# Head parts, propagation, in-degrees and attention steps of a graph network on one core

### Which function is being tuned?

```python
# L0: sum over edges
agg = segment_sum(x[src], dst);  x = ln(x + agg @ W_rel.T + b_rel + x @ W_root.T)
# L1: self-loops added, deg = in-degree + 1
norm = rsqrt(deg)[src] * rsqrt(deg)[dst]
x = ln(x + relu(segment_sum((x @ W)[src] * norm, dst) + b))
# L2: three times, on edges with src != dst, s = 1/sqrt(out-degree)
h = h + relu(segment_sum((s * (h @ W.T + b))[src], dst) * s[dst]);  x = ln(x + h)
# L3: attention with 8 heads of 16 features, then a feed-forward layer
q, k, v = x @ Wq, x @ Wk, x @ Wv
e = (k[src] * q[dst]).sum(-1) / sqrt(128);  m = segment_max(e, dst)
a = exp(e - m[dst]) / segment_sum(exp(e - m[dst]), dst)
x = ln(feed_forward(ln(segment_sum(v[src] * a, dst) + x)))
```

### What does the change do?

Queries and keys parts stay in SBUF and go to their rows in 96 transfers of 16 partitions, one semaphore for each head, keys first; the score maxima wait for one head at a time. The head weights are loaded with the others, and the loads run in the first aggregation, which waits for `x` in fifths. The three propagation layers and the end of that layer are one block; a layer's bias is added by VectorE to the projected rows, and its output is taken bank by bank. The in-degree sums stand between the products of the first combination; the self-loops of the second layer are added to the counts by VectorE. Of the out-degree sums ScalarE takes two fifths. In attention VectorE multiplies two steps in one instruction, in place of ScalarE's output, TensorE reads the query from `queries` without GpSimd's copy, and two tiles make one turn of the loop.

```diff
-    parts_dram = nc.dram_tensor("head_parts", (2, 3, D, N), BF16).ap()
...
-            load_graph_weights(nc, x, x_t, shapes, w_rel_t, w_root_t, b_rel, w_gcn, b_gcn, w_prop_t, b_prop,
-                               node, feat, eye, ones, ones16, real, w_a, w_b, w_c, w_p, b_a, b_p, b_c)
             aggregated = graph.enter_context(nc.psum_tensor("aggregated", [128, 4096], F32))
 
-            aggregate(nc, "l0", dense, pick, aggregated, node=node, spill=(counts_dram, spilled))
-            combine_l0(nc, aggregated, feat, node, w_a, w_b, b_a, ones, stats)
+            rows_in = sems(graph, nc, *[f"x_in{k}" for k in range(TURNS)])
+            weights_in, bias_in = sems(graph, nc, "weights_in", "bias_in")
+            graph_loads = [(eye[:, :], shapes[:, C_EYE:C_EYE + 128]), (feat[:, :], x_t), (w_a[:, :], w_rel_t),
+                           (w_b[:, :], w_root_t), (w_c[:, :], w_gcn),
+                           (b_c[:, :], b_gcn.unsqueeze(0).broadcast_to([TP, D]))]
+            for layer in range(3):
+                graph_loads += [(w_p[:, layer, :], w_prop_t[layer]),
+                                (b_p[:, layer, :], b_prop[layer].unsqueeze(0).broadcast_to([TP, D])),
+                                (w_heads[:, layer, :], (wq, wk, wv)[layer])]
+            aggregate(nc, "l0", dense, pick, aggregated, node=node,
+                      loads=(x, rows_in, b_rel, b_a, bias_in, graph_loads, real, shapes, weights_in, ones, ones16),
+                      spill=(counts_dram, spilled))
+            combine_l0(nc, dense, aggregated, feat, node, w_a, w_b, stats, in_degree, ones, ones16, real, gcn_scale, eye16,
+                       spilled)
             normalise(nc, "n0", node, stats, rstd)
-            in_degrees(nc, dense, aggregated, in_degree, ones, ones16, real, gcn_scale)
-
-            aggregate(nc, "l1", dense, pick, aggregated, node=node, scale=gcn_scale, own=eye16,
+            aggregate(nc, "l1", dense, pick, aggregated, node=node, scale=gcn_scale,
...
-            scale_row = node
             ready_to_propagate(nc, dense, node, node_dram, out_degree, loops, more_degree, differ, real, eye16,
-                               prop_scale, scale_dram, scale_row, scales_out, spilled)
-            for layer in range(3):
-                aggregate(nc, f"p{layer}", dense, pick, aggregated, scale=prop_scale,
-                          project=(feat, w_p[:, layer, :], b_p[:, layer, :], ones))
-                add_propagated(nc, f"r{layer}", aggregated, scale_row, feat, scales_out)
-            to_nodes_and_add(nc, feat, node, node_dram, nodes_kept, eye, stats, places)
+                               prop_scale, scale_dram, spilled, stored)
+            propagate(nc, dense, pick, aggregated, feat, node, node_dram, w_p, b_p, prop_scale, scale_dram, stored,
+                      scales_out, nodes_kept, eye, stats, places)
...
-            project_heads(nc, node, eye, wq, wk, wv, parts_dram, queries, keys, values, zeros)
             with ExitStack() as most:
                 maxima = most.enter_context(nc.sbuf_tensor("maxima", [TP, TILES, HEADS], F32))
-                score_maxima(nc, counts_dram, queries, keys, maxima, eye)
+                column = most.enter_context(nc.sbuf_tensor("sm_column", [TP, 2, TILES, TP], F16))
+                column_in = sems(most, nc, "sm_column_in0", "sm_column_in1")
+                head_in = sems(most, nc, *[f"head{h}_in" for h in range(HEADS)])
+                with ExitStack() as parts_kept:
+                    parts = parts_kept.enter_context(nc.sbuf_tensor("parts", [D, 2, 3, N], BF16))
+                    project_heads(nc, node, mixed, eye, w_heads, counts_dram, parts, queries, keys, values, zeros, column,
+                                  column_in, head_in)
+                    score_maxima(nc, counts_dram, parts, queries, keys, maxima, mixed, eye, column, column_in, head_in)
...
+                per = TILES // TURNS
+                for k in range(TURNS):
+                    sp.dma_start(node[:, k * per * D:(k + 1) * per * D].rearrange("p (t d) -> p t d", d=D),
+                                 x[k * per * TP:(k + 1) * per * TP, :].rearrange("(t p) d -> p t d", p=TP)
+                                 ).then_inc(rows_in[k], 16)
+                sp.dma_start(b_a[:, :], b_rel.unsqueeze(0).broadcast_to([TP, D])).then_inc(bias_in, 16)
+                for to, of in graph_loads:
+                    sp.dma_start(to, of).then_inc(weights_in, 16)
...
+            def sum_over(j):
+                if j:
+                    act.wait_ge(row_summed, j)
+                act.activation(summed_over[:, :], dense[:, j * N:j * N + HALF], ACT.Copy,
+                               accum_out=out_degree[:, 0, j:j + 1]).then_inc(row_summed, 1)
...
-                dve.tensor_reduce(out_degree[:, j:j + 1], dense[:, j * N:(j + 1) * N], AX_X, ALU.add)
+                dve.tensor_reduce(out_degree[:, 1, j:j + 1], dense[:, j * N + HALF:(j + 1) * N], AX_X, ALU.add)
...
+            def degrees(n):
+                g, j = divmod(n, TILES)
+                at, w = SUM_GROUPS[g]
+                if j == 0:
+                    pe.wait_ge(staged_set, max(FIRST, g % 3 + 2))
+                    if g >= 3:
+                        pe.wait_ge(row_set, g - 2)
+                if j == TILES // 2 and g:
+                    place(g - 1)
+                ins = matmul(pe, sums_at(g), ones16[:, :], dense[:, j * N + at:j * N + at + w], j == 0, j == LAST)
+                if j == LAST:
+                    ins.then_inc(summed, 1)
+
             for i in range(TILES):
                 pe.wait_ge(staged_set, i // 4 + 1)
                 if i >= 2:
                     pe.wait_ge(added, i - 1)
                 at = combined_at(aggregated, i)
-                matmul(pe, at, staged_tile(staged, i), w_rel[:, :], True, False)
-                matmul(pe, at, tile(feat, i, TP), w_root[:, :], False, False)
-                matmul(pe, at, ones[0:1, 0:TP], b_rel[:, :], False, True).then_inc(product, 1)
+                matmul(pe, at, staged_sums(i), w_rel[:, :], True, False)
+                matmul(pe, at, tile(feat, i, TP), w_root[:, :], False, True).then_inc(product, 1)
+                for n in range(i * PER_TILE, (i + 1) * PER_TILE):
+                    degrees(n)
+            place(GROUPS - 1)
...
+            dve.wait_ge(spilled, 16 * TILES)
+            diagonal = dense[:, 0:LAST * (N + TP)].rearrange("p (j c) -> p j c", c=N + TP)[:, :, 0:TP]
+            dve.tensor_tensor(diagonal, diagonal, eye16[:, :].unsqueeze(1).broadcast_to([TP, LAST, TP]), ALU.add)
+            corner = dense[:, LAST * (N + TP):LAST * (N + TP) + TP]
+            dve.tensor_tensor(corner, corner, eye16[:, :], ALU.add)
...
+def propagate(nc, dense, pick, aggregated, feat, node, node_dram, w_p, b_p, prop_scale, ...)
...
+        @block.sync
+        def _(sp):
             sp.wait_ge(stored, 32)
             sp.dma_start(scale_row[:, :], scale_dram.unsqueeze(0).broadcast_to([D, N])).then_inc(scales_out, 16)
-
-
-def add_propagated(nc, tag, aggregated, scale_row, feat, scales_out):
-    with ExitStack() as ctx:
...
+            def split(t):
+                layer, j = divmod(t, TILES)
+                whole, left, part = full[:, t % 2, :], rest[:, t % 2, :], parts[:, t % PARTS_KEPT, :, :]
+                before = SPLIT_STEPS * t
+                dve.wait_ge(rows_set, t + 1)
+                dve.scalar_tensor_tensor(out=whole, in0=b_p[:, layer, :], scalar=prop_scale[:, j:j + 1],
+                                         in1=rows[:, t % ROWS, :], op0=ALU.mult, op1=ALU.add).then_inc(parts_step, 1)
...
+            for layer in range(LAYERS):
+                first = layer * TILES
+                if layer == 1:
+                    dve.wait_ge(scales_out, 16)
+                if layer:
+                    of = layer - 1
+                    gain(of, 0), gain(of, 1), add(of, 0), gain(of, 2), add(of, 1), gain(of, 3), add(of, 2)
+                    split(first)
+                    gain(of, 4), add(of, 3), gain(of, 5), add(of, 4)
+                    split(first + 1)
+                    gain(of, 6), add(of, 5), add(of, 6)
+                for j in range(2 if layer else 0, TILES):
+                    split(first + j)
+                fill(layer)
...
+            def project_tile(t):
+                layer, j = divmod(t, TILES)
+                if t:
+                    pe.wait_ge(rows_set, t)
+                if layer:
+                    pe.wait_ge(added, (layer - 1) * GROUPS + j // 4 + 1)
+                matmul(pe, projection, tile(feat, j, TP), w_p[:, layer, :], True, True).then_inc(projected, 1)
+
+            def products(t):
+                layer, j = divmod(t, TILES)
+                for k in range(3):
+                    for g, (c, w) in enumerate(SUM_GROUPS):
+                        if layer and j == 0 and k == 0:
+                            pe.wait_ge(gained_set, (layer - 1) * GROUPS + g + 1)
```

(195 more changed lines are left out.)

493 lines of the change are left out of this document (217 added, 276 removed).

### Where does the old version spend its time?

The page is one execution under the profiler, slowest core; times in us unless marked ns, Lnnn a source line. Parts: engine busy times, 40 slices in busy tenths (PEclk is TensorE's granted clock), DMA queues, the critical chain, the costliest instruction groups (busy, mean ns, idle before and its releaser), DMA issues. The chain is left out here.

```text
span 3488.6 us, 65501 instructions
## 1 busy us (share of the span) xinstructions
PE 2667.4 (76%) x23581; PEld 1389.5 (40%) x23581; DVE 2603.4 (75%) x5570; ACT 1144.5 (33%) x1679; POOL 229.6 (7%) x52
## 2 busy tenths in 40 slices
PE   0115777769896989894199999999799989989963
PEld 0112443334543444442122222222266666666653
DVE  8888999941197121215099999999798999999976
ACT  0002555520111000002111111111187877878842
POOL 5002000000000000002000000000021211211100
PEclk9998999989797999996555555555599999999987
DMA  0000000056000000002900000000000000000000
GB/s 19 0 0 1 1 1 1 1 144 136 1 1 19 20 0 1 1 1 60 149 29 28 28 28 28 28 28 19 21 24 29 31 25 28 31 31 22 22 8 19
DMA packets 102359, 92.86 MB, mean 27 GB/s; under 512 B 86254, under 2 KB 91560, under 8 KB 101600
## 3 DMA queue, kind: packets, MB, share of 16 engines
q1 hardware_dynamic: 100560, 79.57, 8.1%
q10 hardware_dynamic: 1552, 9.64, 1.7%
HBM read 60.40 MB, written 28.65 MB: 26 GB/s over the span
## 5 line engine op out<-in xcount | busy, mean ns | idle before, releaser
L1667 DVE SCALAR_TENSOR_TENSOR weights<-exps,at_column 128x1024 f32<-128x1024 f32 x625 | 723.3, 1226 | 64.1 <-ACT exps L1652 48.7
L1454 DVE CUSTOM_DVE_ANT_0 lowered<-sm_psum,barred 128x800 f32<-128x800 f32 x800 | 730.9, 985 | 23.4 <-PE sm_psum L686 18.8
L686 PE MATMUL sm_psum<-keys,queries 96*128 96x512 bf16 x1600 | 659.0, 530 | 58.1 <-DVE partial L1454 33.8
L1652 ACT ACTIVATE exps<-at_psum 128x1024 f32<-128x1024 f32 x625 | 640.3, 1025 | 165.0 <-PE at_psum L686 112.7
L686 PE MATMUL at_psum<-at_query,keys 99*128 99x128 bf16 x5000 | 399.5, 225 | 53.9 <-POOL at_query L1586 53.9
L686 PE MATMUL at_psum<-weights,values 128*17 128x128 f32 x10000 | 405.7, 280 | 23.3 <-DVE weights L1667 22.9
L686 PEld LDWEIGHTS at_psum<-at_query,keys 99*128 99x128 bf16 x5000 | 292.7, 100 | 183.4 <-issue 168.9
L1431 ACT ACTIVATE barred<-sm_psum,big 128x512 bf16<-128x512 f32 (+1 forms) x175 | 111.8, 641 | 662.7 <-PE sm_psum L686 662.5
L686 PE MATMUL aggregated<-dense,p_parts 128*128 128x512 f16 (+1 forms) x1575 | 324.2, 362 | 2.0 <-DVE p_parts L866 2.0
L636 DVE TENSOR_SCALAR wide<-across,feat 128x512 f16<-128x512 f16 (+3 forms) x1432 | 323.6, 297 | 0.0
L686 PEld LDWEIGHTS sm_psum<-keys,queries 96*128 (+1 forms) x1600 | 123.6, 116 | 492.7 <-DVE partial L1454 431.8
(11 more groups left out here) (282 smaller groups left out, 2202.4 us busy)
## 6 DMA issues: line engine op xcount, KB each, us to landing
edge_counts<-dense SPq DMA_DIRECT2D x25, 800.0 KB, 9.4
sm_column<-edge_counts SPq DMA_DIRECT2D x25, 800.0 KB, 4.4
at_column<-edge_counts SPq DMA_DIRECT2D x25, 800.0 KB, 5.3
queries<-head_parts SPq DMA_DIRECT2D x6, 800.0 KB, 27.7
keys<-head_parts ACTq DMA_DIRECT2D x6, 800.0 KB, 38.7
head_parts<-parts SPq DMA_DIRECT2D x1, 2400.0 KB, 7.3
head_parts<-parts ACTq DMA_DIRECT2D x1, 2400.0 KB, 28.0
feat<-in_x_t ACTq DMA_DIRECT2D x1, 1600.0 KB
```

The source lines that it names most:

```text
L686: return pe.matmul(out, lhs_t, rhs, start=start, stop=stop, skip_group_check=True)
L1454: dve.tensor_tensor_reduce(lowered[:, n % 2, 0:w], buffer(n)[:, 0:w], barred[:, s, c * W:c * W + w], 1.0, -FMAX, ALU.subtract, ALU.max, pa ...
L1652: act.activation(exps[:, j % UN, :, :], scores_at(j), ACT.Exp, scale=SCORE_SCALE).then_inc(exp_set, 1)
L1667: dve.scalar_tensor_tensor(out=weights[:, u, :, :], in0=exps[:, u, :, :], scalar=FMAX, in1=edges, op0=ALU.min, op1=ALU.mult).then_inc(weig ...
```

### What were the times without the change?

| | us |
|---|---|
| median of 3 runs | 3508.52 (3493.64 to 3531.24) |
| the profiled execution's own time | 3490.42 |
| its span in the trace | 3488.6 |
| TensorE busy | 2667.4 (76%) |
| VectorE busy | 2603.4 (75%) |
| ScalarE busy | 1144.5 (33%) |
| GpSimd busy | 229.6 (7%) |

### What was expected?

The prediction took the kernel as a row of stages behind barriers, each with its own limit, and summed stage by stage: 199 us off 3508 gives 3310 us, with 3225 to 3405 eight times in ten.

### Faster or slower?

Faster: a run takes 4.9% less time than it did.

| | before | after |
|---|---|---|
| median, us | 3519.53 of 4 runs | 3342.81 of 4 runs (3322.83 to 3362.12) |
| ratio after to before | | 0.9507, 95% interval 0.941 to 0.9604 |
| profiled execution's own time, us | 3490.42 | 3362.12 |
| its span in the trace, us | 3488.6 | 3360.3 |

A forecast was written before the change was run, and what follows sets the result against it.

The forecast's parts named there:

- Loads: At the start, engines wait some 17 us for inputs; waiting for a fifth of one input saves 14 us.
- Combination and in-degrees: First combination and in-degrees: interleaved, TensorE hardly waits; if the clock rises to 1.0 both take about 60 us, saving 20.
- Second aggregation: The second aggregation loses 75 small products, saving 6 us.
- the store of the scales: Before propagation, the store of the scales no longer holds the barrier (1120 to 1130 us), saving 17 us.
- the hollows between layers: In propagation, hollows of 15 us between layers close by half, saving 14 us.
- 20 for the bias: In propagation, 75 bias products leave a TensorE that is full, saving 20 us.
- 8 for the end: The end of propagation overlaps, saving 8 us.
- Head parts: Head stage, about 85 us of little but transfers: the round trip goes and scoring starts with head 0, saving 45 us.
- The forecast's strongest doubt: Head stage: transfers of 16 partitions run at a third of the bandwidth, holding the maxima back 150 us; slower overall, 0.02.
- Its other doubt: Score products: the query address in a register slows 5000 of them by 20 ns each, 100 us; slower overall, 0.02.
- Attention: Attention, 805 us: two-step VectorE instructions and no GpSimd copy (up to 50 us) together save 55 us.
- pairs for 24 us: Attention on VectorE: a pair takes 2306 ns, less 68, so 1119 ns a step instead of 1158, saving 24 us.

### Why the prediction came out as it did

The forecast was 3310 us (3225 to 3405), a gain of 199 us; the median after is 3342.81, a gain of 177 by medians, of 171 from the lowest run before (3493.6) to the lowest after (3322.8), and of 168 in the touched stages of the two traces. The direction and range held, but the largest single term was wrong and several others were mis-sized. That the sum came near is in part luck: attention gave 44 us less than forecast, while propagation with its two ends gave 16 more and the combination 5.

**Main cause.** Two blocks make most of the gain. Propagation with its two ends became 75 us shorter (17.3, 47.0 and 10.2), and the head stage 47 us. With the bias put back on TensorE propagation's products took 413.8 us instead of 378.8, so moving that product away makes 35 of the 47; with the head parts sent through DRAM again, and all heads waited for at once, the head stage took 119.9 us instead of 80.5, so the direct route, with a signal for each head, makes 39 of the 47. The other parts of the change (loads, combination, store of the scales, end of propagation) were not put back one by one; their figures are differences between the two traces.

In what follows, "said" and "measured" are microseconds saved.

**Loads, said 14, measured 7.5.** TensorE waited 14.6 us from the last count to the first product, instead of 22.1. It now waits for a fifth of the input only, and that still took two thirds of the time.

**Combination and in-degrees, said 20, measured 24.9.** The forecast held only if putting the in-degree products between those of the combination lifted the clock. It did: they fill TensorE between the others, and the granted clock is 1.00 from 900 to 950 us, where the combination alone had 0.50.

**Second aggregation, said 6, measured 5.0**, and **the store of the scales, said 17, measured 17.3**: both right.

**Propagation, said 14 for the hollows between layers, 20 for the bias and 8 for the end; measured about 9, 35 to 39 and 10.** From the last product of one layer to the first of the next it takes 6.2 us instead of 13.4, but the tiles next to it are slower, so both passages together give 9 us. The mis-sized term is the bias: the product of a single row of ones with it costs 0.52 us a tile (5.27 against 4.75), not 0.27.

**Head parts, said 45, measured 47.4**: right. The forecast's strongest doubt was that transfers of 16 partitions would run at a third of the bandwidth; they moved 129 to 167 GB/s at a full DMA share, where the loads from DRAM before moved 115 to 150 (1680 to 1730 us). Its other doubt, that a query address in a register slows every score product, did not come true either: one took 224 ns on average before and after.

**Attention, said 55, measured 11.2.** This is the step that failed. It took the trace's row, TensorE waiting 43.3 us in 700 for GpSimd's copy of the query, as the cost of the copy. Restoring the copy cost 5.1 us. The stop was the edge of TensorE's loop, where the branch goes back to its start: 11 stops of 3.9 us in 700 us before. Without the copy they were still there, now two in each turn, 59.6 us in 700. The branch itself is recorded with 3.3 to 4.4 us when it goes back and with 0.08 us the one time that it doesn't, and the transfers that bring instructions fall into the stops. With the loop written out attention fell from 794.1 to 722.8 us and the kernel to 3256.6. With 24 small products ahead of the loop, the second stop vanished and attention took 766.6 us. The 71 us are more than the stops' 60, in part because the granted clock no longer falls behind them (0.95 over 700 us of the kernel after, 1.00 over 600 us with the loop written out). In attention, then, the change shortened the work between two edges by about 2 us and lengthened the edge by as much; a turn took 65 us both times. What was won lies outside the turns, which are one fewer.

The Trainium skill (Runtime: NRT & Kernel Launch, Instruction fetch mechanics) has a rule for such a stop: "A taken branch whose target isn't in the current 2-page window forces a DMA fetch of the target page before execution can continue". The traces agree: the sequencer's record of the branch lasts 3.3 to 4.4 us, one or two transfers of instructions begin inside each stop, and writing the loop out removes it. By that rule a target close to the end of a page would need the next page at once; the second stop, one product behind the first and gone when the start moved, fits, but where the page ends was not seen.

The other half of that term, pairs for 24 us, had the right size for the instruction (2287 ns against a forecast of 2306) and the wrong limit. While the stops stand, TensorE sets the pace: with VectorE taking single steps again, attention took 3.6 us more. Only with the loop written out is VectorE full, 595 of 600 us, and only there would the forecast's sum for it have applied.

**The measured medians** also hold a term that is not of the change: VectorE's first instruction took 0.81 us in the trace before and 40.48 in the trace after. In the traces of all six experiments it took between 0.8 and 4.0 us. The Trainium skill (SBUF — State Buffer, SBUF: two separate sides) describes the port pair that VectorE and GpSimd share as an exclusive lock, held for a whole instruction. This trace goes further: the instruction stood through a train of a dozen zeroings and ended 0.5 us after the last. Moving the zeroings was not tried, so this cause is argued, not shown.

### What carries over to other kernels?

A wait that the profile puts down to an engine can belong to the loop: count the stops and compare their number with the turns, and look whether the engine named was working for this product or a later one. Where a large loop body runs on the engine that sets the pace, try it written out before anything inside it is tuned; here that was worth 71 us, six times what the reworked steps brought. And after any edit look at the loops of untouched stages too, since a few instructions more or less ahead of a loop went with 27 us in one and 45 us in another. The profile can tell such a stop from a true wait: the loop's branch is recorded with microseconds instead of nanoseconds, or the instruction queue moves data in the stop.

### What did the runs show of the hardware?

- The edge of a large loop costs one or two stops: 3.9 us a turn on TensorE before, 6.0 after (59.6 us in ten turns), 3.15 after 24 products were put ahead, 6.2 with the query copied, none with the loop written out. The loop has some 1200 products a turn. A branch that goes back takes 3.3 to 4.4 us there, one that doesn't 0.08 us.
- Transfers of 16 KB on the instruction queue begin inside these stops. Straight code needs about as many (101 against 114 in 620 us) and does not stop for them.
- Behind a double stop of 5.6 us TensorE ran 5.8 us at a granted clock of 0.50 before it returned to 1.00.
- On VectorE a like stop came up with a loop of some 270 instructions: 3.3 and 0.8 us a turn in the maxima when code ahead of it was shorter, 45 us in all, with 50 transfers of 8 KB on the instruction queue in 650 us, and neither stops nor transfers in the kernel after. The branch is recorded there with 0.06 us only.
- GpSimd's copy of 99x1024 bfloat16 elements took 4 to 7.4 us beside single VectorE steps (median 4.1 over the kernel), and 1.8 us on average beside pairs; why was not tried.
- One VectorE instruction of 0.81 us stretched to 40.48 us beside a train of zeroings on GpSimd.
